# Cross-attention with 64-row score tiles, 128-row maxima tiles, one value product per key tile and an unrolled TensorE program

**Profiler page.** One profiled execution on the slowest core, in us unless ns is written; L12 is line 12 of the kernel. 1 busy time (PEld: TensorE's weight loads), 2 busy tenths in 40 slices (PEclk: granted clock), 3 DMA queues, 4 the chain that ended last, 5 costly groups with the idle time before them and its releaser, 6 DMA issues.

```text
span 1016.3 us, 21720 instructions
## 1 busy us (share of the span) xinstructions
PE 911.3 (90%) x7093; PEld 414.3 (41%) x7093; DVE 693.2 (68%) x1427; ACT 629.0 (62%) x1072; POOL 642.8 (63%) x751
## 2 busy tenths in 40 slices
PE   6757779999999999999999999999987888998892
PEld 3644333433433433433433433433334344444451
DVE  4577787787777777777777777776546655556644
ACT  3122128678778778778778778776775556666661
POOL 5777856585586586586586587543235466666664
PEclk9657889999999999999999999999999999999997
DMA  5000430203202202202202204101010111111001
GB/s 133 1 1 1 114 81 2 74 2 74 74 2 73 73 0 73 73 6 67 73 13 60 73 20 115 44 14 31 2 51 1 65 64 64 59 37 64 32 1 33
DMA packets 27063, 46.67 MB, mean 46 GB/s; under 512 B 5394, under 2 KB 15354, under 8 KB 27010
## 3 DMA queue, kind: packets, MB, share of 16 engines
q1 hardware_dynamic: 27010, 46.02, 16.7%
HBM read 26.16 MB, written 0.87 MB: 27 GB/s over the span
## 4 chain that ended last, share of the span: by engine, by line
PE 60%; POOL 12%; issue 11%; DVE 7%; ACT 4%; POOLq 2%; DMA 2%; DVEq 1%; SPq 1%; ACTq 0%
PE PS L1461 16%; PE PS L1428 14%; PE PS L1446 14%; POOL hlo L720 7%; PE PS L1297 4%; PE PS L1299 3%; PE PS L1298 3%; DVE mxs L1183 2%; PE PS L1310 2%; POOL wlo L712 1%; POOL tsm L540 1%; PE PS L1363 1%; DVE xe L1217 1%; DMA cb<-comb 1%; ACT exact L771 1%
## 5 line engine op out<-in xcount | busy, mean ns | idle before, releaser
L1183 DVE TENSOR_REDUCE mxs<-PS 128x1 f32<-128x481 f32 (+3 forms) x624 | 397.5, 654 | 127.2 <-PE PS L1428 98.8
L840 ACT ACTIVATE pr<-PS 128x800 f32<-128x800 f32 (+1 forms) x384 | 320.8, 837 | 144.9 <-PE PS L1446 141.6
L1428 PE MATMUL PS<-khi,qbd 128*128 128x481 f16 (+3 forms) x624 | 234.4, 378 | 10.4 <-DVE mxs L1183 10.1
L1461 PE MATMUL PS<-pr,vs 128*18 128x200 f32 x3072 | 205.9, 340 | 3.7 <-ACT pr L840 3.4
L1446 PE MATMUL PS<-qs,ks 109*128 109x400 f16 (+1 forms) x768 | 195.9, 336 | 0.0
L720 POOL TENSOR_TENSOR hlo<-hh,hhi 128x400 f16<-128x400 f32 x128 | 126.9, 1002 | 95.3 <-ACT hhi L902 95.2
L608 POOL TENSOR_TENSOR xlo<-exact,xhi 128x512 f16<-128x512 f32 (+1 forms) x48 | 52.9, 1103 | 138.5 <-ACT exact L763 138.5
L1231 DVE TENSOR_TENSOR hh<-sg,PS 128x400 f32<-128x400 f32 x128 | 72.4, 567 | 95.0 <-ACT sg L909 87.9
L1428 PEld LDWEIGHTS PS<-khi,qbd 128*128 128x128 f16 (+1 forms) x624 | 60.8, 98 | 123.1 <-issue 62.3
L1461 PEld LDWEIGHTS PS<-pr,vs 128*18 128x18 f32 x3072 | 51.8, 96 | 123.9 <-issue 102.3
L909 ACT ACTIVATE sg<-PS 128x400 f32<-128x400 f32 x128 | 63.8, 498 | 47.1 <-PE PS L1299 47.0
(11 more groups left out here) (215 smaller groups left out, 1573.1 us busy)
## 6 DMA issues: line engine op xcount, KB each, us to landing
ks<-khi SPq DMA_DIRECT2D x128, 90.2 KB, 3.1
ct<-in_ctx SPq DMA_DIRECT2D x16, 704.0 KB
ks<-klo SPq DMA_DIRECT2D x64, 90.2 KB, 2.2
cb<-comb SPq DMA_DIRECT2D x6, 800.0 KB, 4.1
wst<-in_L_ffn_Wg SPq DMA_DIRECT2D x8, 256.0 KB, 2.9
wst<-in_L_ffn_Wu SPq DMA_DIRECT2D x8, 256.0 KB, 3.0
wst<-in_L_ffn_Wd SPq DMA_DIRECT2D x8, 256.0 KB, 3.8
cb<-comb SPq DMA_DIRECT2D x2, 600.0 KB, 5.3
```

The costliest lines, as they stand in the source:

```text
L840: nc.scalar.activation(pr[h][0:w, :, :, :].rearrange("p g h q -> p g (h q)"), score[h][0:w], ACT.Exp, scale=SCALE).then_inc(exp_done, 1)
L1183: nc.vector.reduce_max(mxs[s][0:w, rt, c:c + 1], mxp[unit_slot(s, unit)][0:w, 0:CHW[c]], AXL.X)\
L1428: nc.tensor.matmul(mxp[unit_slot(s, unit)][0:w, 0:CHW[c]], rows, khi[s][:, CHO[c]:CHO[c] + CHW[c]], start=True, stop=True).then_inc(mx_fil ...
L1461: last = nc.tensor.matmul(pvp[32 * c:32 * c + 2 * VW, 2 * N * h:2 * N * (h + 1)], vs[s][:, place:place + 2, :].rearrange("p g i -> p (g i) ...
```

**Starting point.**

| what | value |
|---|---|
| device time, median of 3 (range) | 1022.23 us (1021.66 to 1024.69) |
| span of the profiled execution | 1016.3 us |
| TensorE busy, share of the span | 911.3 us, 90% |
| VectorE busy | 693.2 us, 68% |
| ScalarE busy | 629.0 us, 62% |
| GpSimd busy | 642.8 us, 63% |
| mean granted clock of TensorE | 0.953 |
| first exponential of the first batch ends, on the chain of waits | 157.5 us |
| two batches, by an activation that recurs on the chain (437.70 less 286.37 us, four batches) | 75.7 us |
| last copy of the value sums starts | 748.7 us |

**Task.**

```python
def _L0_xattn_ref(q, k, v, qln_g, qln_b, kvln_g, kvln_b, Wq, Wk, Wv, Wg, bg, Wo):
    ...
    b, lq, d = q.shape            # 16, 100, 128
    lv = v.shape[1]               # 1444
    qn = _layernorm(q, qln_g, qln_b)
    q_ = qn @ Wq.T
    kk = _layernorm(k, kvln_g, kvln_b) @ Wk.T
    vv = _layernorm(v, kvln_g, kvln_b) @ Wv.T
    qh = q_.reshape(b, lq, NHEAD, DHEAD)      # 16 heads of 8
    kh = kk.reshape(b, lv, NHEAD, DHEAD)
    vh = vv.reshape(b, lv, NHEAD, DHEAD)
    scores = jnp.einsum('bqhd,bkhd->bhqk', qh, kh) / np.sqrt(DHEAD)
    attn = jax.nn.softmax(scores, axis=-1)
    y = jnp.einsum('bhqk,bkhd->bqhd', attn, vh).reshape(b, lq, d)
    g = jax.nn.sigmoid(qn @ Wg.T + bg)
    return y * g @ Wo.T
```

**Patch.** Scores: the key operand `ks` and the query operand `qs` are laid out in four groups of 32 rows (24 rows of the split product, one row of ones or of the maximum, the rest zero times something finite). A score product then takes 64 rows with 200 columns; a step has four of them, two that use rows 0 to 63 and two that use rows 64 to 127, alternating, and each pair writes two banks. Maxima: the (head, query) rows are ordered in blocks of 32 queries, so that twelve tiles have 128 rows, and the last 4 queries of all heads make a thirteenth; VectorE transposes the maxima in 32 x 32 blocks itself, and GpSimd subtracts them from the query rows (`place_max`), so that the product M0, the masks for 13 rows and the old assembly of `qs` are gone. Values: the two halves of a key tile are multiplied together in every second step, from four buffers `pr`. The first unit of maxima of a step moves ahead of the filling product. TensorE's program has all 16 batches unrolled in place of a loop over pairs. `ks` and the query rows are brought into their layout through DRAM. In the prologue, the third batch's context is loaded, measured and normed earlier, and constants are set by VectorE.

```diff
@@ constants
+    PARTS = 1 + 3 * DH
+    QT32 = N // 32
+    REST = N - 32 * QT32
+    RT = HG * QT32 + 1
...
+        ks = [sb(f"ks{i}", [P, HG, KT * P], F16, early) for i in range(2)]
-        qs = [sb(f"qs{i}", [DEPTH, RT * P], F16, early) for i in range(2)]
-        pr = [sb(f"pr{i}", [P, 2, HG, N], stack=early) for i in range(2)]
+        qs = [sb(f"qs{i}", [P, HG, 2, N], F16, early) for i in range(2)]
+        qless = sb("qless", [P, HG, N], F16, early)
+        pr = [sb(f"pr{i}", [P, 2, HG, N], stack=early) for i in range(4)]
...
@@ sync: the operands through DRAM
+                    for i, part in enumerate((khi[s], klo[s])):
+                        sp.dma_start(k_dram[s, i], part[:, :]).then_inc(k_stored, 16)
+                    sp.wait_ge(k_stored, 32 * (n + 1))
+                    for k, i in enumerate((0, 0, 1)):
+                        for j in range(GR):
+                            sp.dma_start(sheets(ks[s], k, j)[:, :, 0:S], heads(k_dram[s, i], j)).then_inc(ks_in[s], 16)
...
@@ gpsimd
+            def place_max(batch):
+                n, s = num(batch), batch[1]
...
+                pool.wait_ge(max_done, n + 1)
...
+                nc.gpsimd.tensor_tensor(qless[:, :, full:N], src[:, :, full:N],
+                                        rows[:, HG * full:HG * full + HG * REST].rearrange("p (g i) -> p g i", g=HG),
+                                        ALU.subtract)
+                nc.gpsimd.tensor_tensor(qless[:, :, 0:full], src[:, :, 0:full],
+                                        rows[:, 0:HG * full].rearrange("p (g i) -> p g i", g=HG),
+                                        ALU.subtract).then_inc(max_taken, 1)
+                pool.drain()
+                shape = [P, HG, 2, N]
+                nc.gpsimd.tensor_tensor(qs[s][:, :, :, :], qless[:, :, :].unsqueeze(2).to_broadcast(shape),
+                                        pairmask[:, :].unsqueeze(1).unsqueeze(3).to_broadcast(shape),
+                                        ALU.mult).then_inc(qs_done, 1)
...
@@ scalar: the exponential
-                        wait_past(act, pv_done, STEPS * n + u - 1)
-                        nc.scalar.activation(pr[h][0:w, :, :, :].rearrange("p g h q -> p g (h q)"), score[h][0:w],
+                        wait_past(act, pv_done, KT * n + u // 2 - 1)
+                        nc.scalar.activation(pr[u % 4][0:w, :, :, :].rearrange("p g h q -> p g (h q)"), score[h][0:w],
                                              ACT.Exp, scale=SCALE).then_inc(exp_done, 1)
...
@@ vector
+                for s in range(2):
+                    last = nc.vector.memset(ks[s][:, k, :].bitcast(F32), TWO_ONES)
...
-                            nc.vector.reduce_max(mx[:, :], mxs[s][:, :, :], AXL.X).then_inc(max_done, 1)
+                            nc.vector.reduce_max(mx[:, :, 0], mxs[s][:, :, :], AXL.X)
+                            dve.drain()
+                            wait_past(dve, max_taken, n)
+                            nc.vector.transpose(mrow[:, :, :].rearrange("p t i -> p (t i)"),
+                                                mx[:, :, :].rearrange("p t i -> p (t i)")).then_inc(max_done, 1)
...
@@ tensor
-            def score_step(batch, u):
+            def score_step(batch, u, among):
...
-                for g in range(2):
-                    group = 2 * h + g
-                    last = nc.tensor.matmul(score[h][0:w, g, :], ks[s][:, group, P * kt:P * kt + w],
-                                            qs[s][:, GW * group:GW * group + GW], start=True, stop=True)
+                for i in range(2):
+                    r = 2 * h + i
+                    for g in range(2):
+                        rows = slice(64 * g, 64 * g + 32 + PARTS)
+                        last = nc.tensor.matmul(score[h][:, g, 2 * N * i:2 * N * i + 2 * N],
+                                                ks[s][rows, r, P * kt:P * kt + P],
+                                                qs[s][rows, r, :, :].rearrange("p a q -> p (a q)"), start=True, stop=True)
+                among()
                 last.then_inc(scored, 1)

-            def value_step(batch, u):
+            def value_step(batch, kt):
...
-                pe.wait_ge(exp_done, STEPS * n + u + 1)
-                for c in range(HG):
...
+                pe.wait_ge(exp_done, STEPS * n + 2 * kt + 2)
+                for h in range(2):
+                    for c in range(HG):
+                        place = kt * H + 2 * (HG * h + c)
+                        last = nc.tensor.matmul(
+                            pvp[32 * c:32 * c + 2 * VW, 2 * N * h:2 * N * (h + 1)],
+                            vs[s][:, place:place + 2, :].rearrange("p g i -> p (g i)"), pr[(2 * kt + h) % 4][:, :, c, :],
+                            start=(kt == 0 and h == 0), stop=(kt == KT - 1), skip_group_check=True)
                 last.then_inc(pv_done, 1)
...
                     if "C" in has:
-                        score_step(batch, u)
+                        score_step(batch, u, first_unit)
...
-                    if "C" in has and u > 0:
-                        value_step(batch, u - 1)
+                    if "C" in has and u % 2 and u > 1:
+                        value_step(batch, u // 2 - 1)
...
-            phases(pe, phase)
-            value_step(last_batch, STEPS - 1)
+            phases(pe, phase, peeled=B)
+            value_step(last_batch, KT - 1)
```

More of the change, by code:

```diff
@@ L19 @@
+import struct
 from contextlib import ExitStack
@@ L147, in decoder_layer @@
     UNITS = RT * CH
-    MROW = 96
-    DEPTH = MROW + RT
+    PARTS = 1 + 3 * DH
+    UNIT = [(tile, c) for cc in range(QT32) for c in range(CH) for tile in (QT32 * r + cc for r in (2, 0, 3, 1))]
+    UNIT += [(RT - 1, c) for c in range(CH)]
     TF = -(-KT // 4)
@@ L163, in decoder_layer @@
     NF = len(fills_of("ABCD"))
-    assert D == P and STEPS == 2 * KT and KC * KCW == S and B % 2 == 0 and GW <= BANK
+    assert D == P and STEPS == 2 * KT and KC * KCW == S and B % 2 == 0 and GW <= BANK and HG * REST <= 32
     def later(batch, k):
@@ L190, in phases @@
             phase((p // 2, p % 2), stages(p, B))
[L191 to L194, removed]
+        if peeled < B - 2:
+            with eng.Fori(1, (B - peeled) // 2) as j:
+                for s in range(2):
+                    phase((j, s), "ABCD")
+        for p in range(max(B - peeled, 2), B):
             phase((p // 2, p % 2), stages(p, B))
@@ L247, in repeat, with heads, sheets @@
         return ap.unsqueeze(1).to_broadcast([n, k, ap.shape[1]])
+    q_dram = nc.dram_tensor("q_dram", (2, P, TOK), F16, kind="Internal").ap()
+    k_dram = nc.dram_tensor("k_dram", (2, 2, P, S), F16, kind="Internal").ap()
+    def heads(part, j):
+        return part.rearrange("(r j d) s -> j d r s", r=HG, d=DH)[j]
+    def sheets(planes, k, j):
+        return planes[32 * j + 1 + DH * k:32 * j + 1 + DH * k + DH, :, :]
     with ExitStack() as ctx:
@@ L307, in decoder_layer @@
         XT = sb("XT", [P, TOK], stack=first)
-        QT = sb("QT", [P, TOK], stack=first)
+        qt_only = ExitStack()
+        QT = sb("QT", [P, TOK], stack=qt_only)
+        qt_only.close()
+        qlo = sb("qlo", [P, 2 * TOK], F16, first)
         KVH = sb("KVH", [N, B, 3 * P], stack=first)
@@ L440, in load_context @@
                 n, s = num(batch), batch[1]
[L441 to L446, removed]
+                if not isinstance(n, int) or n > 1:
+                    sp.wait_ge(ctx_normed, n - 1)
+                    wait_past(sp, scored, STEPS * (n - 4) + CONTEXT_AT)
                 src = t["ctx_1024"]
@@ L480, in phase @@
                         load_expert(0, s)
-                ahead = later(batch, 3)
-                if not isinstance(batch[0], int) or 2 <= num(ahead) < B:
-                    load_context(ahead)
                 if "B" in has:
                     n, s = num(later(batch, 1)), later(batch, 1)[1]
-                    if isinstance(n, int):
-                        wait_past(sp, scored, STEPS * (n - 1))
+                    wait_past(sp, scored, STEPS * (n - 1))
+                    if isinstance(n, int) and n == 0:
+                        sp.wait_ge(ones_done, 1)
                     sp.wait_ge(klo_done, KC * (n + 1))
[L490 to L495, removed]
+                    for i, part in enumerate((khi[s], klo[s])):
+                        sp.dma_start(k_dram[s, i], part[:, :]).then_inc(k_stored, 16)
+                    sp.wait_ge(k_stored, 32 * (n + 1))
+                    for k, i in enumerate((0, 0, 1)):
+                        for j in range(GR):
+                            sp.dma_start(sheets(ks[s], k, j)[:, :, 0:S], heads(k_dram[s, i], j)).then_inc(ks_in[s], 16)
+                ahead = later(batch, 4)
+                if not isinstance(batch[0], int) or 3 <= num(ahead) < B:
+                    load_context(ahead)
+            phases(sp, phase, peeled=6)
             def load_comb(pair, s, cols=slice(0, TOK)):
@@ L570, in _ @@
```

(98 more changed lines are left out.)

84 lines of the change are left out of this document (40 added, 44 removed).

**After the run.** The kernel needs nearly the same time, 0.45% less.

The kernel after takes 1017.08 us (median of 5, 1015.09 to 1021.17) where the kernel before, on the same chip, takes 1021.98 us (median of 5): a ratio of 0.9955, 95% interval 0.9934 to 0.9976. It is faster by half a per cent; 5 per cent were forecast.

A forecast was written before the change was run, and what follows sets the result against it. The prediction took TensorE to bound the loop: 37.8 us a batch would fall to 34.5 us, 3.3 us saved, times 15.5 batches 51 us. 1022 less 51 gave 971 us, between 947 and 1000 us.

The forecast's parts named there:

- That TensorE bounds the loop before: Loop of the kernel before: TensorE busy 99.75 of 100 us at granted clock 1.00, DVE 77 and ACT 76.
- The scores overlap in pairs and save 0.13 us a step, 3.1 us a batch: Score products in the loop: 64-row pairs run side by side, taking some 0.13 of 0.40 us off each step.
- The way to the other side that I had named: Loop: 64-row products do not overlap, four cost 37 us more in all, against 18 us from values: 1041 us; slower 0.08.
- Value products once a key tile save 1.2 us a batch: Value products in the loop: one changeover of about 0.1 us saved in two steps, 1.2 us a batch.
- TensorE alone would fall to 33.5 us a batch: TensorE's time in the loop: from 37.8 us a batch to 33.5 us, before any stalls.
- Waits for VectorE and ScalarE cost 1.0 us: Loop: reductions and exponentials, with two banks each, stall TensorE, 1.0 us; a batch then takes 34.5 us.
- the stalls would come where projections are read: Loop: TensorE stalls in the steps where projections are also read; no size of its own given.
- In the prologue VectorE and GpSimd swap work, about even: Prologue: work exchanged between VectorE and GpSimd, with about no net effect on the time.
- DMA, GpSimd and the unrolled program off the path: GpSimd's shorter assembly of the queries and the DMA through DRAM were to lie off the path; no saving counted.

**Why the prediction was wrong.**

The forecast was 971 us, with 51 us saved; the kernel takes 1017.08 us, 4.9 us less than before. The main cause: the 64-row score products, which were to bring 3.1 us a batch, bring nothing, and of the 2.8 us a batch by which TensorE's work did fall, 2.2 us came back as waits for VectorE, while the prologue took another 8.4 us back.

- **That TensorE bounds the loop before: right.** It was busy for 99.75 us in 100 and idle for 0.10 us in a batch of 37.83.
- **"The scores overlap in pairs and save 0.13 us a step, 3.1 us a batch": this step failed.** They do overlap: the two products of a pair start 4 ns apart (median). But a product of maxima followed by scores holds TensorE for 310 ns instead of 214, and the last score product holds it for 178 ns before the next product of maxima, where 86 ns do with full rows. With the same four products over all 128 rows (each adds the scores of two heads, which changes the values and no shape) TensorE's work is 34.83 us a batch, with 64 rows 34.90 us: in the 64-row form the scores take 2.0 us less and the products of maxima around them 1.9 us more. The form with all 128 rows took 1011.5 us in all, so the 64-row tiles cost time here. The Trainium skill, "TensorEngine Tiling (Array Packing)", section Tiling Modes (Key Properties), says that a change of tiling mode drains the engine. The trace agrees, with 96 ns on the way in and 92 ns on the way out. With the way out in it, the slot of the four products is 64 ns shorter than with full rows (280 against 344 ns), and the 96 ns of the way in are more than that. I had read the price of such a changeover off the value products and charged it to them alone. The way to the other side that I had named, products that do not overlap and cost 0.1 us a step more for being four, is not what happened either: four full-row products took 8.89 us a batch, where the two of the kernel before took 9.01 us.
- **"Value products once a key tile save 1.2 us a batch": right in kind, too small.** Made alone in the kernel before, this took 1.86 us a batch out of TensorE's work, with 1010.7 us in all: more than the whole change brought.
- **"TensorE alone would fall to 33.5 us a batch": too low, 34.9 us.** The missing 1.4 us are the 3.1 us of the scores, less three things that the sum had too small or not at all: the values (0.66 us more than assumed), the removed transposition of maxima (0.32 us), and a remainder of about 0.7 us. That remainder, the difference between the value products alone with that transposition taken off (35.55 us) and the form with 128-row scores (34.83 us), is not shown by any run of its own; the new order of the products is the likeliest place.
- **"Waits for VectorE and ScalarE cost 1.0 us": too small, 2.3 us, all for VectorE.** I had seen that VectorE's mean load leaves room (28.4 us of 37.2 in a batch), and not that units of maxima are bound to steps, one or two to a step, while the steps have become uneven: 0.6 to 1.5 us of TensorE's work without value products, 1.4 to 2.6 us with them (1.1 to 2.3 us before). Some of the short steps have two units for 0.8 to 1.0 us of TensorE's work, and two reductions of 652 ns do not fit into them; in a long step VectorE is idle. With reductions of half the columns (which leaves half of the keys out of the maxima) the kernel took 992.2 us, and TensorE waited 0.98 us a batch before products of maxima in place of 1.93. The other half is an order that the change broke: TensorE makes the first unit of a step ahead of the output projection O, VectorE reads O ahead of that unit. That the stalls would come where projections are read was right for this wait. With VectorE's order turned, the kernel took 1008.7 us; the wait after O (0.95 us a batch) went, and half of it came back after the transposed value sums Y, for whose bank TensorE then waited 0.84 us in place of 0.35.
- **"In the prologue VectorE and GpSimd swap work, about even": wrong, 8.4 us longer.** Four operations of 256 columns that place each batch's last four queries held VectorE for 7.9 us ahead of the first reductions. Given to GpSimd, the kernel took 1010.2 us, 6.9 us less. On VectorE they took 1.3 to 3.0 us each: two beside GpSimd's norm of the next context (2.75 us an operation), two beside its placing of other queries (1.2 us an operation), and each ended 0.28 us after GpSimd's operation; on GpSimd they took 0.64 us. The Trainium skill, "SBUF — State Buffer", section Who interferes with whom, says that a VectorE instruction with two inputs in SBUF contends with a GpSimd instruction that reads SBUF, and calls the ports that the two share an exclusive lock. The trace agrees in that the operation that began at 114.68 us lasted, by its record, 0.28 us beyond GpSimd's subtraction (117.08 us). The other 1.5 us have no run of their own. VectorE, which now sets the constants of `ks` and measures the third context, was 3.8 us late even before these four operations (the last part of the low queries began at 114.13 us, 110.32 in the kernel before); and with the value products alone taken once a key tile, which changes no more than two addresses in the prologue, the first copy of value sums came 1.9 us later than before (195.72 against 193.81 us).
- **DMA, GpSimd and the unrolled program off the path: right for the loop.** In four middle batches every wait of TensorE was for VectorE, none for a DMA or GpSimd. The unrolling brought nothing that the traces show: in the kernel before, the one full batch that lies outside TensorE's loop took 37.89 us and those in it 37.69 to 37.89.

What follows the last copy of value sums is 2.2 us longer in the profiled execution after (269.8 against 267.6 us), though its program is the same; the other changed kernels had 268.3 to 269.9 us. It goes along with the granted clock. Leaving out the closing 15 to 17 us, which have the lower level of 1.2 GHz in every trace, TensorE had that level after the last copy for 3.4 us in the kernel before, and for 10.2 us in the kernel after. Over all seven traces, 3.4 us at that level go with 267.6 and 268.3 us, 6.8 us with 268.9 and 269.3, 10.2 us with 269.8, 269.8 and 269.9. No run tested this, and why the clock fell more often is open.

**What to carry to other kernels.**

A tiled form of a matmul is worth its overlap less the way in and out, and that price shows on its neighbours: read the slot of the product before it and of the last one in it, not the tiled group alone. When work leaves the engine that bounds a loop, look at how the remaining steps are filled and in which order the partner engine serves them; a partner with a load of 76% still stalls it when its work comes two to a step in uneven steps, or in another order. Small operations put at the head of a chain deserve a look at what the neighbouring engine does at that moment.

**What the runs showed of the hardware.**

- Going from full-array products to 64-row products cost 96 ns, and coming back 92 ns, at a granted clock of 1.00; inside, two products of a pair start 4 ns apart. The changeover to the 32-column groups of the value products costs about the same (a product of maxima of 481 columns holds the engine for 307 ns ahead of them, 214 ns ahead of full-array products).
- A VectorE product of two SBUF operands of 256 columns took 1.3 to 3.0 us beside GpSimd operations of 1.2 to 2.75 us, each ending 0.28 us after one of these; the same operation on GpSimd took 0.64 us.
- A reduction of 481 columns out of PSUM took 652 ns and one of 240 columns 0.41 us, so halving the columns took away less than half.
